# Layernorm of the next group moved to ScalarE and emitted inside the current group

## The diff under test

In `emit_ln` the sum, the subtraction and the scaling go from VectorE to ScalarE (`activation` with `Identity`, the sum through `accum_out`), so all seven steps of a tile are on ScalarE. Loaded and normalised tiles have four buffers each in place of two. The four layernorms of group g + 1 are emitted within group g, one after the last products of each head; at the start of group g + 1 only the transposes and their copies are emitted. The last stage of the kernel keeps two buffers for x. The strips before the experts use the new `emit_ln` and the four buffers, in their old order.

```diff
--- before.py
+++ after.py
@@ -221,18 +221,20 @@
             sl = ln_slot_ctr[0] % 8
             ln_slot_ctr[0] += 1
             c0 = sl * 8
-            after0 = [x_ev, e_c, ln_slot_ev.get(sl)] + list(extra_after)
-            e1 = S.emit("dve", lambda e: e.reduce_sum(stats[:, c0:c0 + 1], x_st[x_slot][:],
-                                                      AX.X), after=after0, ms=True)
+            after0 = [x_ev, e_c, ln_slot_ev.get(sl), ln_sq_ev[0]] + list(extra_after)
+            e1 = S.emit("act", lambda e: e.activation(sqd, x_st[x_slot][:], AF.Identity,
+                                                      accum_out=stats[:, c0:c0 + 1]),
+                        after=after0, ms=True)
             e2 = S.emit("act", lambda e: e.activation(stats[:, c0 + 1:c0 + 2],
                                                       stats[:, c0:c0 + 1], AF.Identity,
                                                       scale=consts[:, 1:2]), after=[e1], ms=True)
-            e3 = S.emit("dve", lambda e: e.tensor_scalar_add(x_st[x_slot][:], x_st[x_slot][:],
-                                                             stats[:, c0 + 1:c0 + 2]),
+            e3 = S.emit("act", lambda e: e.activation(x_st[x_slot][:], x_st[x_slot][:],
+                                                      AF.Identity,
+                                                      bias=stats[:, c0 + 1:c0 + 2]),
                         after=[e2], ms=True)
             e4 = S.emit("act", lambda e: e.activation(sqd, x_st[x_slot][:], AF.Square,
                                                       accum_out=stats[:, c0 + 2:c0 + 3]),
-                        after=[e3, ln_sq_ev[0]], ms=True)
+                        after=[e3], ms=True)
             ln_sq_ev[0] = e4
             e5 = S.emit("act", lambda e: e.activation(stats[:, c0 + 3:c0 + 4],
                                                       stats[:, c0 + 2:c0 + 3], AF.Ln,
@@ -241,9 +243,9 @@
             e6 = S.emit("act", lambda e: e.activation(stats[:, c0 + 4:c0 + 5],
                                                       stats[:, c0 + 3:c0 + 4], AF.Exp,
                                                       scale=consts[:, 4:5]), after=[e5], ms=True)
-            e7 = S.emit("dve", lambda e: e.tensor_scalar_mul(xn_bf[xn_slot][:],
-                                                             x_st[x_slot][:],
-                                                             stats[:, c0 + 4:c0 + 5]),
+            e7 = S.emit("act", lambda e: e.activation(xn_bf[xn_slot][:], x_st[x_slot][:],
+                                                      AF.Identity,
+                                                      scale=stats[:, c0 + 4:c0 + 5]),
                         after=[e6], ms=True)
             ln_slot_ev[sl] = e7
             ln_chain[0] = e7
@@ -321,6 +323,10 @@
             sqd = AFr[:, 8192:9216]
             xn_bf.append(AFr[:, 9216:10240])
             xn_bf.append(AFr[:, 10240:11264])
+            xn_bf.append(AFr[:, 11264:12288])
+            xn_bf.append(AFr[:, 12288:13312])
+            x_st.append(AFr[:, 13312:14336])
+            x_st.append(AFr[:, 14336:15360])
 
             pan_ring = Ring(2)
             prod_sl = [prod[0][:, 0:512], prod[0][:, 512:1024],
@@ -328,8 +334,8 @@
             prod_ev = {i: None for i in range(4)}
             wo_ring = Ring(2)
             prod_ring = Ring(2)
-            x_ring = Ring(2)
-            xn_ring = Ring(2)
+            x_ring = Ring(4)
+            xn_ring = Ring(4)
             vt_ring = Ring(2)
             s_ring = Ring(2)
 
@@ -339,23 +345,28 @@
 
             sc_state = {"first": True, "aft0": None, "last": None}
 
-            def emit_front_ln(g):
+            def emit_front_ln_tile(g, tt):
+                slot, rel = x_ring.acquire()
+                e_x = S.emit("sp", lambda e, slot=slot, g=g, tt=tt: e.dma_start(
+                    out=x_st[slot][:], in_=xf[g * TPG + tt * 128: g * TPG + (tt + 1) * 128, :]),
+                    after=[rel], dma=f"x{slot}")
+                xnslot, xnrel = xn_ring.acquire()
+                e_ln = emit_ln(e_x, slot, xnslot, extra_after=[xnrel] + e_trig)
+                x_ring.release(slot, e_ln)
+                return (e_ln, xnslot)
+
+            def emit_front_xnT(lns):
                 last = None
-                for tt in range(NT):
-                    slot, rel = x_ring.acquire()
-                    e_x = S.emit("sp", lambda e, slot=slot, g=g, tt=tt: e.dma_start(
-                        out=x_st[slot][:], in_=xf[g * TPG + tt * 128: g * TPG + (tt + 1) * 128, :]),
-                        after=[rel], dma=f"x{slot}")
-                    xnslot, xnrel = xn_ring.acquire()
-                    e_ln = emit_ln(e_x, slot, xnslot, extra_after=[xnrel] + e_trig)
-                    x_ring.release(slot, e_ln)
+                for tt, (e_ln, xnslot) in enumerate(lns):
                     e_tr = emit_xn_transpose2(e_ln, xnslot, xnT_f[:], 512, tt * 128)
                     xn_ring.release(xnslot, e_tr)
                     last = e_tr
                 return last
 
+            pend = [emit_front_ln_tile(0, tt) for tt in range(NT)]
             for g in range(NG):
-                e_xnT = emit_front_ln(g)
+                e_xnT = emit_front_xnT(pend)
+                pend_next = []
                 _stop(f"g{g}_ln")
 
                 k_ev_last = []
@@ -440,6 +451,8 @@
                             sc_state["first"] = False
                             prod_ev[prslot] = e_smm
                             sc_state["last"] = e_smm
+                        if g + 1 < NG and gg == 3 and len(pend_next) < NT:
+                            pend_next.append(emit_front_ln_tile(g + 1, len(pend_next)))
 
                 _stop(f"g{g}_q")
                 e_sc = S.emit("dve", lambda e: e.tensor_scalar_mul(sco[:], PD[1][0:16, 0:512],
@@ -634,6 +647,10 @@
                         wo_last[h] = e_se
                 group_wo_done = wo_last[3]
                 sc_state["aft0"] = bank_ev[("PD1T",)][0]
+                if g + 1 < NG:
+                    while len(pend_next) < NT:
+                        pend_next.append(emit_front_ln_tile(g + 1, len(pend_next)))
+                    pend = pend_next
                 bank_ev[("PD2", 0)] = bank_ev.get(("PD2", 0), [])
                 bank_ev[("PD2", 1)] = bank_ev.get(("PD2", 1), [])
                 _stop(f"g{g}_wo")
@@ -731,7 +748,7 @@
             acc_ev = {}
             for g in range(NG):
                 aft_m = ffn_guard + [e_xnT_strip[g]]
-                if g == 2:
+                if g >= 2:
                     aft_m += [ln_chain[0], e_xnT_all]
                 e_acc0 = S.emit("dve", lambda e, g=g: e.memset(
                     acc[:, g * 4096:(g + 1) * 4096], 0.0), after=aft_m, ms=True)
@@ -844,11 +861,13 @@
             e_expert_done = [last_y_mm[0]] + [acc_ev[t] for t in range(16)]
             e_spill_tot = [S.dma_event("s0"), S.dma_event("s1")]
             out_evs = []
+            fin_ev = {0: None, 1: None}
             for t16 in range(16):
-                slot, rel = x_ring.acquire()
+                slot = t16 % 2
+                rel = fin_ev[slot]
                 e_x = S.emit("sp", lambda e, slot=slot, t16=t16: e.dma_start(
                     out=x_st[slot][:], in_=xr[t16 * 128:(t16 + 1) * 128, :]),
-                    after=[rel], dma=f"x{slot}")
+                    after=[rel, x_ring.last[slot]], dma=f"x{slot}")
                 sslot, srel = s_ring.acquire()
                 e_s = S.emit("sp", lambda e, sslot=sslot, t16=t16: e.dma_start(
                     out=s_stg[sslot][:], in_=s_scr[t16 * 128:(t16 + 1) * 128, :]),
```

## The program it belongs to

```python
xn = _layernorm(x, axis=-1)          # (x - mean) / sqrt(var + 1e-5)
q = (xn @ Wq + bq).reshape(b, s, h, d)      # k and v alike, h = 4, d = 1024
scores = (einsum('bshd,bsgd->bshg', qr, kr) + einsum('bshd,bsgd->bshg', qi, ki)) * scale
attn = softmax(scores, axis=-1)             # 4 x 4 for each token
out = einsum('bshg,bsgd->bshd', attn, v)
s = swapaxes(out, 1, 2).reshape(b, s, h * d) @ Wo + bo
g = silu(sum over 8 experts of gate * (silu(xn @ W1.T) @ W2.T))
x = x + s * g
```

## The kernel as it stood

| what | before |
|---|---|
| time, median of 3 | 6078.09 us (6072.9 to 6638.04) |
| profiled execution, its own time | 6071.51 us |
| span of its slowest core | 6069.9 us |
| TensorE busy | 5005.6 us, 82% |
| VectorE busy | 1600.5 us, 26% |
| ScalarE busy | 1049.1 us, 17% |
| end of the last output-projection matmul to the first K matmul of the next group, three times | 40.4, 42.0, 38.0 us |
| TensorE busy within 573 to 614 us (one such place) | 8.8 us |
| strips before the experts, 2200 to 2395 us: TensorE, VectorE, ScalarE busy | 52.2, 76.1, 56.3 us |

### Profiler output for the unedited kernel

The page is one execution under the profiler, slowest core; times in us unless marked ns, Lnnn a source line. Parts: engine busy times, 40 slices in busy tenths (PEclk is TensorE's granted clock), DMA queues, the critical chain, the costliest instruction groups (busy, mean ns, idle before and its releaser), DMA issues.

```text
span 6069.9 us, 57241 instructions; the slowest of 8 cores (6047.1 to 6069.9 us)
## 1 busy us (share of the span) xinstructions
PE 5005.6 (82%) x22368; PEld 2209.3 (36%) x22368; DVE 1600.5 (26%) x2024; ACT 1049.1 (17%) x1861; POOL 371.8 (6%) x678
## 2 busy tenths in 40 slices
PE   4845874685578444999999999999999999999990
PEld 2222222222222222444444444444444444444440
DVE  2642334153224524111212121212121211111112
ACT  1120121112021112111111111111111111111111
POOL 0000000000000010000010010010100100101000
PEclk9787887878677776999999999999999999999995
DMA  4324432533443271112122131131221311312204
GB/s 85 56 49 83 83 62 39 101 70 49 70 83 62 36 132 31 28 30 54 28 48 36 28 56 28 28 56 28 44 41 28 56 28 28 56 28 44 41 1 135
DMA packets 138918, 314.33 MB, mean 52 GB/s; under 512 B 13474, under 2 KB 50594, under 8 KB 126370
## 3 DMA queue, kind: packets, MB, share of 16 engines
q0 software_dynamic: 121520, 268.50, 25.7%
q1 hardware_dynamic: 17138, 42.18, 2.2%
HBM read 566.50 MB, written 12.58 MB: 95 GB/s over the span
## 4 chain that ended last, share of the span: by engine, by line
PE 77%; DVE 8%; DMA 7%; issue 3%; ACT 3%; SPq 0%; DVEq 0%; ACTq 0%; POOLq 0%
PE PD L819 29%; PE PD L788 29%; PE PD L305 10%; DVE AB L535 4%; PE PD L434 4%; PE PD L598 3%; DMA wor<-wo_h 2%; DMA wpan<-wk_p 2%; ACT vt_st L497 1%; DMA s_stg<-s_scr 1%; DVE prod L422 1%; PE PD L286 1%; PE PB L506 1%; DMA s_scr<-s_stg 1%; ACT AFr L233 1%
## 5 line engine op out<-in xcount | busy, mean ns | idle before, releaser
L788 PE MATMUL PD<-AB 128*128 128x512 bf16 x8192 | 1790.6, 379 | 0.7 <-ACT AB L795 0.7
L830 DVE SCALAR_TENSOR_TENSOR AFr<-PD,gate,AFr 128x1024 f32<-128x1024 f32 x512 | 657.1, 1283 | 2861.4 <-PE PD L819 2861.4
L788 PEld LDWEIGHTS PD<-AB 128*128 128x128 bf16 x8192 | 802.8, 98 | 967.4 <-issue 3.1
L795 ACT ACTIVATE AB<-PD 128x512 bf16<-128x512 f32 x1024 | 612.1, 598 | 2910.0 <-PE PD L788 2910.0
L819 PE MATMUL PD<-wpan,AB 128*128 128x512 bf16 x4096 | 894.6, 379 | 1.5 <-DVE AFr L830 1.5
L305 PE MATMUL PD<-xnT_f,wpan 128*128 128x512 bf16 x3072 | 745.9, 400 | 72.8 <-DMA wpan<-wq_p 37.1
L819 PEld LDWEIGHTS PD<-wpan,AB 128*128 128x128 bf16 x4096 | 400.2, 98 | 485.5 <-issue 1.9
L819 PE MATMUL PD<-xnT_f,AB 128*128 128x512 bf16 x2048 | 483.8, 379 | 0.0
L305 PEld LDWEIGHTS PD<-xnT_f,wpan 128*128 128x128 bf16 x3072 | 304.6, 102 | 452.4 <-issue 158.0
L422 DVE SCALAR_TENSOR_TENSOR prod<-AB,wcl 128x512 bf16<-128x512 bf16 x512 | 346.3, 747 | 252.8 <-ACT AB L407 162.7
L598 PE MATMUL PD<-wor,AB 128*128 128x512 bf16 x1024 | 278.3, 436 | 109.4 <-DMA wor<-wo_h 86.2
(11 more groups left out here) (78 smaller groups left out, 1450.0 us busy)
## 6 DMA issues: line engine op xcount, KB each, us to landing
AB<-w1t POOLq DMA_DIRECT2D x256, 256.0 KB, 13.4
wpan<-wk_p POOLq DMA_DIRECT2D x32, 1024.0 KB, 8.8
wpan<-wq_p POOLq DMA_DIRECT2D x32, 1024.0 KB, 8.2
wpan<-wv_p POOLq DMA_DIRECT2D x32, 1024.0 KB, 8.2
wor<-wo_h POOLq DMA_DIRECT2D x64, 512.0 KB, 6.2
wpan<-w2t POOLq DMA_DIRECT2D x128, 256.0 KB, 7.0
x_st<-xr SPq DMA_DIRECT2D x32, 512.0 KB, 4.3
xnT_f<-w2t POOLq DMA_DIRECT2D x64, 256.0 KB, 4.9
```

Of the source, the lines that this page charges most:

```text
L788: last = S.emit("pe", lambda e, lhs=lhs, dc=dc, pp=pp, g=g: e.matmul(PD[0][:, pp * 512:pp * 512 + 512], lhs, xnT_ffn[:, dc * 2048 + g * 51 ...
L795: e_sil = S.emit("act", lambda e, fc=fc, pp=pp: e.activation(hT[:, fc * 512:fc * 512 + 512], PD[0][:, pp * 512:pp * 512 + 512], AF.Silu), ...
L830: e.scalar_tensor_tensor(acc[:, t16 * 1024:t16 * 1024 + 1024], PD[bi][:], gate[:, t16 * 8 + ex:t16 * 8 + ex + 1], acc[:, t16 * 1024:t16 * ...
```

## Measured

The edit saved 1.4% of the run time.

The kernel with the change takes 5995.98 us (median of 9 executions, lowest 5980.89). Against the kernel before, executed beside it, the ratio is 0.986 with a 95% interval of 0.9841 to 0.9878: 1.4% faster, about 85 us.

The account below looks back on a forecast made before the run. TensorE waits at three group boundaries on a serial chain of evictions, x load and layernorms, 120 us together. Sum: -93 + 15 + 3 - 3 = -78 us, giving 6,000 us, 1.3% faster, range 5,975 to 6,035 us.

Parts of the forecast that it names:

- the sum's largest term: Three attention group boundaries: moving the layernorms into the group before removes 3 x 31 = 93 us of TensorE waiting.
- a warmer clock: First K matmuls of the groups: a warmer clock may return 3 us.
- the other terms: Outside the boundaries: strips before the experts +15 us, first group +3, warmer clock in the first K matmuls -3.
- the layernorm hides in the product stage: Product stage, one tile per head: ScalarE idles about 20 us between query evictions, and one tile needs about 6.
- the rival: ScalarE's layernorm delays query evictions 6 us in 12 heads, 16 tiles cost 3 us more each: 6,105 us; no separate chance.
- what remains: At each group boundary: 32 transposes and their copies stay, eight transposes about 1.96 us, about 9 us in all.
- the K panels would be there: Start of the K stage: panels issued at 560 us take 14 to land, so they are there.
- The strips: Before the experts: 16 exposed tiles at about 8.6 us against 6.8, 14 to 16 us net lost over four strips.
- The first group: Start of the kernel: the first group loses about 3 us.

## Review

### Why the prediction was right in the time and wrong in some of its terms

The main cause of the outcome: TensorE no longer waits for the next group's layernorm at the three group boundaries, because that layernorm is emitted within the group before. The boundaries took 41.5, 42.1 and 42.0 us (medians over the cores) and take 6.4 us each, which is 106 us; 17 us were given back in the strips before the experts, and some 8 us in other stages. The forecast was 6,000 us, 1.3% faster; the kernel took 5,996 us, and the ratio is 0.986 (0.9841 to 0.9878).

The mechanism and the sign were right. The step that failed is the sum's largest term, what the boundaries give: forecast -93 us, measured -106. A second step failed beside it: the K stages were forecast 3 us shorter in all for a warmer clock, with nothing for the loads of x that now run beside the K panels, and they became 3 us longer. That the total came out within 4 us is partly luck: the boundaries gave 13 us more than forecast, and the other terms, forecast at +15 us together, came to +26.

- That the layernorm hides in the product stage: right. A tile takes 6.1 us there, and ScalarE then idles for 16 more. The stage from the first Q eviction to the first V eviction grew by 1.4 us at most (medians), and the rival, 6 us for each of 12 heads, did not occur.
- What the boundary gives, mis-sized in two ways. The gap before was read on the slowest core, 120 us in all, where the medians add up to 126. And what remains was put at 9 us, with eight transposes at the 1.96 us that they took in the old gap, where the granted clock was 0.53, close to the lower level of 1.2 GHz. Once the gap is closed they follow the output projection at once, at a granted clock of 1.00, the level of 2.4 GHz, and eight start to end in about 1.1 us. With the waits for their copies the whole takes 6.4 us.
- That the K panels would be there: right for the first two. TensorE ran its first 64 K matmuls without a wait for them, and then waited for the third.
- The strips: forecast 14 to 16 us longer net, measured 17.4. A tile went from 6.8 to 8.79 us, not 8.6; a pass with a bias column takes 1.15 us and not the 1.06 us of the squares. With the old layernorm put back in the strips alone they took 192.9 us in place of 211.2, so the loss is the engine move.
- The first group: forecast +3 us, measured +2.0.
- A warmer clock in the first K matmuls, forecast -3 us in all: the clock came, the time mostly did not. The first 17 us of the second K stage had a granted clock of 0.83 before and 1.00 after, and the same 64 matmuls kept TensorE busy for 14.1 us in place of 16.7 (windows below). But the stage then waits for its next panel (timelines of the slowest core of each): 1.81 us before, 5.94 us after (before, the core that is slowest after waited 4.03 us). In the fourth K stage, which loads no x, the median fell by 2.0 us.
- Put at nothing without a reason: the loads of x for the next group run beside the K panels. The prediction looked at whether the panels had landed, not at what would be transferred beside the later ones. The second and third K stage grew by 3 us each in spite of the warmer start. With those loads held back until the Q stage they took 77.0 and 78.3 us in place of 82.9 and 81.4, and the median span fell by 7.5 us. The fourth K stage was 2 us shorter in that run too, with nothing changed in it, so the direction is well supported and the size is known only roughly.

First 64 K matmuls of the second group and what follows them, before and then after:

```profile
614.24 16.72 PE L305 MATMUL PD<-xnT_f,wpan 128*128 128x512 bf16 x64 [0.82 <-ACT xnT_f L290]
632.77 7.07 PE L305 MATMUL PD<-xnT_f,wpan 128*128 128x512 bf16 x32 [1.81 <-DMA wpan<-wk_p]
```

```profile
577.06 3.61 PE L307 MATMUL PD<-xnT_f,wpan 128*128 128x512 bf16 x16 [0.93 <-ACT xnT_f L292]
580.82 10.52 PE L307 MATMUL PD<-xnT_f,wpan 128*128 128x512 bf16 x48 [0.15 <-DVE AB L385]
597.28 7.04 PE L307 MATMUL PD<-xnT_f,wpan 128*128 128x512 bf16 x19 [5.94 <-DMA wpan<-wk_p]
```

Windows of the kernel before, then of the kernel after (window, its length, busy us and instructions of PE, PEld, DVE, ACT and POOL, granted clock, DMA share, GB/s); the first in each is at the boundary, the second opens the K stage:

```profile
573.00:614.00 41.00, 8.77 (x37) 6.54 (x36) 13.20 (x16) 12.83 (x28) 0.00 (x0) 0.53 0.30 79
614.00:631.00 17.00, 16.72 (x64) 6.82 (x64) 3.01 (x4) 2.16 (x4) 0.53 (x1) 0.83 0.31 56
```

```profile
570.00:577.00 7.00, 5.08 (x36) 3.46 (x33) 1.29 (x2) 4.31 (x8) 0.00 (x0) 1.00 0.95 199
577.00:594.00 17.00, 14.13 (x64) 6.10 (x64) 4.20 (x6) 2.75 (x4) 1.06 (x2) 1.00 0.77 185
```

The last column shows what runs beside those matmuls: 56 GB/s in the opening of the K stage before, 185 after. With the loads of x held back it was 101, so x is more than half of the increase.

What the prediction didn't ask is which half of the change earns the gain. The early emission does: with it and the old layernorm, sum, subtraction and scaling on VectorE, the boundaries are just as short (6.4 us) and the median span is 5966.5 us, against 5970.9 with the whole change and 6054.4 before. The new layernorm in the old order made the kernel slower: the boundaries took 48 to 49 us and the median span 6103.4 us. Within the groups the move to ScalarE is worth about 4 us a group, as it keeps the last tile off VectorE's way into the softmax; in the strips it costs 18 us. The kernel with early emission, ScalarE in the groups and VectorE in the strips had the shortest median span, 5952.6 us, though its one time was 6006.84 us. Those spans are medians over 3 to 17 dies for each kernel; the order of the ones that lie within 5 us of each other is not settled by them. No run took apart the early loads of x, the four buffers and the early layernorm: of the 40 us at the first boundary before, on the slowest core, 11.4 passed before the first tile's sum began, in two evictions, their stores and the load of x, and how much of the gain an earlier load alone would bring is not known.

### What to carry to other kernels

Work that stalls the main engine at a stage boundary, and whose inputs have long been there, belongs in the emission order of the stage before, where the engines that do it are idle; look first for a stretch in which they wait for something else, and only then at which engine is faster. A helper used in two places should be sized in each: passes that are free where they are hidden cost their full length, and here 18 us, where they stand on the chain. And work that is emitted earlier lets its transfers start earlier and beside others, so list what shares the DMA engines in the stage that follows.

### What the runs showed of the hardware that was not expected

- Float32 transposes of 128 x 128: eight of them took 1.96 us where the granted clock was 0.53, and 1.09 to 1.12 us at the boundary with a granted clock of 1.00. The length of a remaining step should be taken at the clock that it will have once the gap is closed, not at that of the gap.
- A ScalarE pass over 128 x 1024 float32 took 1148 ns with a bias column and 1056 ns without one, squares with a sum included.
- Four loads of x of 512 KB beside the K panels went with slower panels of 1,024 KB: on one core they landed in 10.2 us where the same core had 8.4 with the loads held back, and over the cores, in the second K stage, in 9.1 us (median) where it was 8.7 in the kernel before.
